# A graph-attention kernel: six mask pairs added by VectorE in PSUM instead of by accumulating DMA, and GpSimd's first-chunk adds issued ahead of its lifts

## What was changed

In chunks 1, 2 and 3 the tiles 0 to 3 (two pairs) are masked "by hand": their int8 masks are loaded to SBUF by a plain DMA, VectorE lifts each tile into PSUM banks 6 and 7, and a second VectorE instruction adds the mask and writes the tile to SBUF. These pairs no longer have an accumulating transfer, and GpSimd lifts none of these tiles; it takes tiles 14 and 26 of chunks 1 and 2 instead. VectorE lifts 5, 2 and 2 later tiles ahead of the four. The scaling of the first sum stands behind tile 3 of chunk 1 instead of tile 2. In chunk 0 VectorE does one take ahead of the shift and lifts tile 26 one take earlier, and GpSimd issues a pair's transfer ahead of its lifts of the pair after.

```diff
--- before.py
+++ after.py
@@ -71,12 +71,22 @@
     SCALE = 2.0 ** 53
     FAR = 3.0e38
     JOINED = CHUNKS - 1
+    HAND_PAIRS = {0: (), 1: tuple(range(2)), 2: tuple(range(2)), 3: tuple(range(2))}
+    HAND_TILES = 2 * 2
     POOL_TILES = {
         0: (27, 29, 31),
-        1: tuple(t for t in range(TILES) if t % 2 == 1),
-        2: tuple(t for t in range(TILES) if t % 2 == 1),
-        3: tuple(t for t in range(TILES) if t % 5 in (2, 4)),
+        1: tuple(t for t in range(HAND_TILES, TILES) if t % 2 == 1 or t in (14, 26)),
+        2: tuple(t for t in range(HAND_TILES, TILES) if t % 2 == 1 or t in (14, 26)),
+        3: tuple(t for t in range(HAND_TILES, TILES) if t % 5 in (2, 4)),
     }
+
+    VECTOR_AHEAD = {0: 0, 1: 5, 2: 2, 3: 2}
+    VECTOR_ORDER = {}
+    for c in range(CHUNKS):
+        hand = [2 * j + i for j in HAND_PAIRS[c] for i in range(2)]
+        own_tiles = [t for t in range(TILES) if t not in POOL_TILES[c] and t not in hand]
+        ahead = VECTOR_AHEAD[c]
+        VECTOR_ORDER[c] = own_tiles[:ahead] + hand + own_tiles[ahead:]
 
     mask_dram = nc.dram_tensor("mask_dram", [PAIRS, CHUNKS, P, 2, CHUNK], int8, kind="Internal").ap()
     x1_dram = nc.dram_tensor("x1_dram", [N, C], fp32, kind="Internal").ap()
@@ -150,8 +160,9 @@
 
     def lifts_by(engine, c, t):
 
-        there = sum(len(POOL_TILES[b]) for b in range(c)) + sum(e <= t for e in POOL_TILES[c])
-        return there if engine == "pool" else c * TILES + t + 1 - there
+        if engine == "pool":
+            return sum(len(POOL_TILES[b]) for b in range(c)) + sum(e <= t for e in POOL_TILES[c])
+        return sum(len(VECTOR_ORDER[b]) for b in range(c)) + VECTOR_ORDER[c].index(t) + 1
 
     def whole(g, k):
 
@@ -160,6 +171,10 @@
     def lows(g, k):
 
         return sum(not whole(h, i) for h in range(g + 1) for i in range(TILES if h < g else k + 1))
+
+    HANDS = [(c, j) for c in range(CHUNKS) for j in HAND_PAIRS[c]]
+    HAND_PLACES = (5, 6)
+    HAND_STEPS = {(c - 1, 14 + j) if j < 2 else (c, 3): h for h, (c, j) in enumerate(HANDS) if h > 1}
 
     def taken_after(task):
 
@@ -345,6 +360,8 @@
         lifted_pool = sem("lifted_pool")
         left_attended = sem("left_attended")
         mask_added = [sem(f"mask_added{j}") for j in range(PAIRS)]
+        hand_in = [sem(f"hand_in{i}") for i in range(len(HAND_PLACES))]
+        hand_masked = sem("hand_masked")
         probs_ready = sem("probs_ready")
         probs_used = sem("probs_used")
         rows_taken = sem("rows_taken")
@@ -401,6 +418,14 @@
                 if n == IN_FIRST:
                     sp.wait_ge(factor_used, 1)
                 sp.dma_start(pen_places[pen_place(n)], mask_dram[j, c, :, :, :]).then_inc(pens_in[pen_place(n)], 16)
+
+            def load_hand(h):
+                c, j = HANDS[h]
+                if h < len(HAND_PLACES):
+                    sp.wait_ge(nearest_turned, 2)
+                else:
+                    sp.wait_ge(hand_masked, 2 * (h - len(HAND_PLACES) + 1))
+                sp.dma_start(pen_places[HAND_PLACES[h % 2]], mask_dram[j, c, :, :, :]).then_inc(hand_in[h % 2], 16)
 
             def load_x(g):
                 sp.dma_start(x_rows[:, :, :], rows_of_group(x, g)).then_inc(xg_in, 16)
@@ -448,9 +473,13 @@
             n = load_many_pens(IN_FIRST - n)
             for i in range(2):
                 sp.wait_ge(x1_out[i], 16 * GROUPS // 2)
+            for h in range(2):
+                load_hand(h)
             load_x1(0)
             for c in range(1, CHUNKS):
                 for t in range(TILES):
+                    if (c, t) in HAND_STEPS:
+                        load_hand(HAND_STEPS[c, t])
                     if t in LATE_STEPS.get(c, ()):
                         n = load_many_pens(1)
                     if (c, t) == (1, 12):
@@ -525,7 +554,9 @@
                                         ALU.subtract).then_inc(lifted_pool, 1)
 
             def add_mask(c, j):
-                pool.wait_ge(lifted_vector, lifts_by("vector", c, 2 * j + 1))
+                for t in (2 * j, 2 * j + 1):
+                    if t not in POOL_TILES[c]:
+                        pool.wait_ge(lifted_vector, lifts_by("vector", c, t))
                 if lifts_by("pool", c, 2 * j + 1) > 0:
                     pool.wait_ge(lifted_pool, lifts_by("pool", c, 2 * j + 1))
                 pool.dma_start(score_pair(j), mask_dram[j, c, :, :, :].rearrange("p i n -> p (i n)"),
@@ -542,13 +573,17 @@
                     if g == GROUPS - 1 and k in EARLY_ADDS:
                         masks_written(1)
                         add_mask(0, EARLY_ADDS.index(k))
+            first_add = (1, HAND_TILES // 2)
             for c in range(CHUNKS):
                 masks_written(2 * c + 1)
                 for j in range(len(EARLY_ADDS) if c == 0 else 0, PAIRS):
+                    if c == 0 or (c, j) == first_add:
+                        add_mask(c, j)
                     for t in range(0 if j == 0 else 2 * j + 2, min(2 * j + 4, TILES)):
                         if t in POOL_TILES[c]:
                             lift(c, t)
-                    add_mask(c, j)
+                    if c > 0 and j not in HAND_PAIRS[c] and (c, j) != first_add:
+                        add_mask(c, j)
                     if c == 0 and j == 6:
                         invert(GROUPS - 1)
                     if 0 < c < JOINED and j in (9, 12):
@@ -762,6 +797,7 @@
 
             def turn_attended(i):
                 pe.wait_ge(shift_made, 2 + i // 2 + (1 if i // 2 < 3 else 0))
+                pe.wait_ge(hand_masked, HAND_TILES * min(i // 2 + 1, JOINED))
                 if i % 2 == 1:
                     pe.wait_ge(rows_taken, i)
                 turn_sum(GROUPS + i, sum_of(i))
@@ -924,7 +960,10 @@
 
             def exponent(c, t):
 
-                act.wait_ge(mask_added[t // 2], 16 * (c + 1))
+                if t // 2 in HAND_PAIRS[c]:
+                    act.wait_ge(hand_masked, 2 * HANDS.index((c, t // 2)) + t % 2 + 1)
+                else:
+                    act.wait_ge(mask_added[t // 2], 16 * sum(t // 2 not in HAND_PAIRS[b] for b in range(c + 1)))
                 nc.scalar.activation(score_tile(t), score_tile(t), ACT.Exp, bias=bias_dst[:, t:t + 1], scale=-SCALE)\
                     .then_inc(probs_ready, 1)
 
@@ -1137,8 +1176,12 @@
                 dve.wait_ge(dst_ready, t // G + 1)
                 dve.wait_ge(src_ready, 2 * c + 2)
                 dve.wait_ge(shift_made, 1 if early else c + 2)
+                by_hand = t // 2 in HAND_PAIRS[c]
+                if by_hand and (c, t) != (1, 0):
+                    dve.wait_ge(hand_masked, 2 * HANDS.index((c, t // 2)) + t % 2)
                 nc.vector.scalar_tensor_tensor(
-                    halves(score_tile(t)), halves(slope_src[:, c * CHUNK:(c + 1) * CHUNK]), slope_dst[:, t:t + 1],
+                    ps[:, 6:8, :] if by_hand else halves(score_tile(t)),
+                    halves(slope_src[:, c * CHUNK:(c + 1) * CHUNK]), slope_dst[:, t:t + 1],
                     first_shift if early else shift, ALU.min, ALU.add).then_inc(lifted_vector, 1)
 
             def find_least(turn, b):
@@ -1281,16 +1324,16 @@
             for b in range(2):
                 find_least(1, b)
             lifts(22, 23)
+            take_both(n + 2)
             dve.wait_ge(sumT_ready, GROUPS)
             for b in range(MASKS):
                 dve.wait_ge(mask_out[b], GROUPS * SLOTS // MASKS * 32)
             make_shift(0, 1)
-            lifts(24, 25)
-            take_both(n + 2)
+            lifts(24, 25, 26)
             take_both(n + 3)
             n += len(FIRST_TASKS)
             keep_shift(0)
-            lifts(26, 28)
+            lifts(28)
             for b in range(2):
                 find_least(2, b)
             nc.vector.tensor_tensor(first_shift, first_shift, shift, ALU.subtract).then_inc(shift_change, 1)
@@ -1298,6 +1341,14 @@
             make_shift(1, 2)
             keep_shift(1)
 
+            def add_pen(c, t):
+                h = HANDS.index((c, t // 2))
+                dve.wait_ge(hand_in[h % 2], 16 * (h // 2 + 1))
+                dve.wait_ge(lifted_vector, lifts_by("vector", c, t))
+                nc.vector.scalar_tensor_tensor(halves(score_tile(t)),
+                                               halves(pen_places[HAND_PLACES[h % 2]][:, t % 2, :]),
+                                               1.0, ps[:, 6:8, :], ALU.mult, ALU.add).then_inc(hand_masked, 1)
+
             def scale_first_sum():
                 dve.wait_ge(probs_used, EARLY)
                 dve.wait_ge(factor_made, 1)
@@ -1306,10 +1357,15 @@
 
             for c in range(1, CHUNKS):
                 finish = iter(())
+                lifted = 0
                 for t in range(TILES):
-                    if t not in POOL_TILES[c]:
-                        lift(c, t)
-                    if c == 1 and t == 2:
+                    upto = VECTOR_ORDER[c].index(t) + 1 if t in VECTOR_ORDER[c] else lifted
```

(6 more changed lines are left out.)

## The program it belongs to

```python
def _L0_gnn_ref(x, evals, evecs, t):                 # evecs is adj, 4096 x 4096, x is 4096 x 128
    coefs = jnp.exp(-evals * jnp.clip(t[0], 1e-08, None))[:, None]
    return jnp.einsum('nk,kc->nc', evecs, coefs * jnp.einsum('nk,nc->kc', evecs, x))

def _L1_gnn_ref(x, adj, W, a):
    Wh = x @ W
    e = jax.nn.leaky_relu((Wh @ a[:128])[:, None] + (Wh @ a[128:])[None, :], 0.2)
    mask = (adj > 0) | jnp.eye(N, dtype=bool)
    e = jnp.where(mask, e, NEG_INF)
    return jax.nn.softmax(e, axis=1) @ Wh

x = _layernorm(x + _L0_gnn_ref(x, L0_gnn_evals, adj, L0_gnn_t), axis=-1)
x = _layernorm(x + _L1_gnn_ref(x, adj, L1_gnn_W, L1_gnn_a), axis=-1)
```

## The kernel as it stood

| | |
|---|---|
| median of 3 runs | 799.46 us (799.23 to 799.52) |
| the profiled execution's own time | 800.43 us |
| its span | 797.7 us |
| TensorE, VectorE, ScalarE, GpSimd busy | 95%, 80%, 75%, 53% |
| mean granted clock of TensorE | 0.98 of full |
| queue of the accumulating mask transfers | 67.11 MB, 30.8% of 16 engines' span |

### One profiled run, no edit

One profiled execution on the slowest core, in us unless ns is written; L12 is line 12 of the kernel. 1 busy time (PEld: TensorE's weight loads), 2 busy tenths in 40 slices (PEclk: granted clock), 3 DMA queues, 4 the chain that ended last, 5 costly groups with the idle time before them and its releaser, 6 DMA issues. The chain is left out here.

```text
span 797.7 us, 10824 instructions
## 1 busy us (share of the span) xinstructions
PE 756.7 (95%) x3358; PEld 518.9 (65%) x3358; DVE 639.7 (80%) x879; ACT 601.1 (75%) x886; POOL 419.0 (53%) x296
## 2 busy tenths in 40 slices
PE   7999999999999999999999999999998598899995
PEld 5788888888888888888877656544443253354442
DVE  5999999998775776789889779899669988979703
ACT  6788888886878787777777756859976777888582
POOL 1000000003676676777877757831955879679901
PEclk9999999999999999999999999999999889989998
DMA  8999999996889898998979995997999999999993
GB/s 339 417 416 415 416 417 416 417 412 248 277 270 323 286 309 285 318 304 276 355 271 326 322 319 175 295 256 206 267 301 280 277 303 295 292 293 287 286 286 88
DMA packets 100517, 246.05 MB, mean 308 GB/s; under 512 B 5843, under 2 KB 59253, under 8 KB 84213
## 3 DMA queue, kind: packets, MB, share of 16 engines
q1 hardware_dynamic: 90912, 178.28, 61.6%
q0 software_dynamic: 9216, 67.11, 30.8%
q10 hardware_dynamic: 340, 0.08, 0.1%
HBM read 174.15 MB, written 20.97 MB: 245 GB/s over the span
## 5 line engine op out<-in xcount | busy, mean ns | idle before, releaser
L501 POOL TENSOR_SCALAR mask<-adjT_high 128x512 int8<-128x512 f32 x96 | 157.4, 1642 | 248.1 <-ACT adjT_high L956 247.9
L1035 DVE TENSOR_TENSOR adjT_low<-ps,adjT_high 128x512 fp32r<-128x512 f32 x192 | 128.7, 686 | 52.6 <-ACT adjT_high L956 51.7
L1035 DVE TENSOR_TENSOR split_low<-work,split_high 128x1024 fp32r<-128x1024 f32 (+1 forms) x129 | 155.8, 1216 | 16.0 <-ACT split_high L837 4.6
L727 PEld LDWEIGHTS ps<-ident,work 128*128 128x128 f32 x1024 | 126.6, 140 | 52.3 <-issue 30.1
L837 ACT ACTIVATE split_high<-work 128x1024 fp32r<-128x1024 f32 x127 | 133.7, 1061 | 32.6 <-PE ps L578 23.1
L727 PE MATMUL ps<-ident,work 128*128 128x128 f32 x1024 | 152.9, 272 | 0.0
L956 ACT ACTIVATE adjT_high<-ps 128x512 fp32r<-128x512 f32 x192 | 113.1, 597 | 49.1 <-PE ps L727 44.1
L758 PE MATMUL ps<-work,values 128*128 128x512 f32 x256 | 115.1, 601 | 5.5 <-ACT work L928 5.5
L758 PE MATMUL ps<-late_rows,values 128*128 128x512 f32 x256 | 116.4, 611 | 2.7 <-ACT late_rows L928 2.7
L578 PE MATMUL ps<-split_high,adjT_high 128*128 128x512 f32 x256 | 100.2, 391 | 4.9 <-DVE split_low L1035 4.9
L578 PE MATMUL ps<-split_high,adjT_low 128*128 128x512 f32 x256 | 99.7, 389 | 0.0
(11 more groups left out here) (116 smaller groups left out, 1195.3 us busy)
## 6 DMA issues: line engine op xcount, KB each, us to landing
work<-in_adj SPq DMA_DIRECT2D x32, 2048.0 KB, 9.7
work<-in_adj SPq DMA_DIRECT2D x63, 1024.0 KB, 12.9
work<-mask_dram POOLq DMA_DIRECT2D x32, 1024.0 KB, 10.0
late_rows<-mask_dram POOLq DMA_DIRECT2D x32, 1024.0 KB, 10.0
mask_dram<-mask SPq DMA_DIRECT2D x64, 256.0 KB, 3.5
turned_pens<-mask_dram SPq DMA_DIRECT2D x34, 256.0 KB, 4.4
pens<-mask_dram SPq DMA_DIRECT2D x30, 256.0 KB, 5.2
x_rows<-in_x SPq DMA_DIRECT2D x32, 64.0 KB, 10.0
```

Source lines behind the costliest of these rows:

```text
L501: nc.gpsimd.tensor_scalar(mask[:, batch % MASKS, first:first + GW], turned_part(g, k), 0.0, None, ALU.is_le).then_inc(masks_pool, 1)
L727: mm = nc.tensor.transpose(ps[:, k % 4, u * P:(u + 1) * P], work[:, s, c:c + P], ident[:, :])
L1035: return nc.vector.tensor_tensor(low, whole, high.bitcast(fp32), ALU.subtract)
```

## Timing with the edit

The edit hardly moved the run time (+0.36%).

The change made the kernel slower: 803.14 us against 799.81 us in the same runs, a ratio of 1.0036 (95% interval 1.0024 to 1.0047), or +2.9 us by the ratio. The forecast was 796.0 us.

What follows compares the result with a forecast made beforehand. The prediction took VectorE's work up to the last take of the nearest masks as the bound; chunk 1's 6 us fewer and chunk 2's 6 us back left 3.5 us of VectorE's waiting: 799.5 - 3.5 = 796.0 us, range 791.0 to 800.3.

Steps and rivals of the forecast that it cites:

- Where VectorE is the bound: Up to the last take of the nearest masks: the end follows TensorE getting past its wait there, at 698.9 us.
- Just in time: Start of chunk 1: 9 lifts and 4 adds, about 16.3 us from 565.7, end with the scaling near 583; VectorE waited until 584.0.
- Chunk 1, 6 us fewer: Chunk 1 behind the point where VectorE had waited until 584.0 us: 5 lifts fewer, 6 us.
- Chunk 2, 6 us back: Chunk 2 ahead of its last take: one lift and four adds more on VectorE, 6 us back.
- the 3.5 us that it gave back: Between chunk 1's start and the last take: VectorE's own waiting for spreading minima and for sums, 5 us, 3.5 given back.
- Behind the last take, nothing: From 700 us on TensorE never waits; chunk 3 is TensorE's, its hand tiles ready about 1 us ahead; no gain counted.
- The sum: Whole kernel: 799.5 - 3.5 = 796.0 us, with the last take at about 695.4 us.
- My way to the other side: First sum's scaling 3 us late behind four adds awaiting loads, chunk 2's 6 us back in full: 802 us; slower given 0.18.

## Review

### Why the prediction was wrong

**What set the time.** The kernel became 0.36% slower because a load was chained to an instruction that the change moved. VectorE searches the masks of coming chunks for each row's nearest column (its takes), and the masks that it needs behind the join of chunk 0's sums, the late ones, are loaded by SP. In their first two places they lie over the shift that the scaling of the first sum still reads; so their load waits for the scaling. The change put the scaling behind the four hand tiles of chunk 1: it ended at 584.6 us instead of 571.5, the load was issued at 584.67, and its data came 6.83 us later. VectorE, which sets the pace up to the last nearest mask, stood still for 5.09 us. With the scaling put ahead of the hand tiles, and all else as changed, the wait was gone, the trace 4.9 us shorter from chunk 1's start to the end, and the kernel took 796.93 us, less than the one before (ratio 0.9959). With the scaling left late and only the load freed from it, by other places for the masks, the same stretch was 3.9 us shorter than the change's (203.0 against 206.9), the time 798.56 us and the ratio 0.9985. In the original kernel, with only that load made to wait until chunk 0's products were done, it took 806.4 us, 0.8% more.

**Where VectorE is the bound: right.** I said that the end follows the moment at which TensorE passes its wait for the last take. With the load made late in the original kernel, VectorE stood for 6.8 us at chunk 1's start and the rest grew by 7.3 us by the trace, 6.4 by the ratio; and the 5 us that VectorE gained there with the scaling early came out at the end.

**"Just in time": the step that failed.** I counted the 9 lifts, the 4 adds and the scaling, found that they end near 583 us where TensorE needs the rescaled sum at 584, and took the step as free. The count was near (the scaling ended at 584.6, 1.6 us later than counted), and TensorE indeed did not wait. But I looked at one reader of the scaling's signal only. The other one is the queue that loads the late masks, and a transfer needs its time behind the signal: with 14 us between the signal and the first late take in the kernel before, VectorE never waited for it. But the trace of that kernel had the numbers: the load landed 8.4 us after its issue, so a signal more than 5.6 us later than before had to cost, and the change moved it by 13. In the sum this term stood at nothing; it measured 5.09 us. By the Trainium skill, page "DMA: Bandwidth & Descriptors", section "Anatomy of one DMA — SWDGE (gpsimd) path", one DMA on that path takes about 2.0 us plus its bytes over 436 GB/s. For 256 KB that gives an estimate of 2.6 us. This load is of the other path and ran beside a row of accumulating transfers that took 85% of the DMA engines' time; the trace of the change has 5.7 to 7.1 us for the loads issued from 584 to 600 us, and the measurement decides.

**Chunk 1, 6 us fewer.** I forecast that VectorE would have 6 us less to do behind the join in chunk 1. With the load in time, the stretch from chunk 1's first product to the spread of the minima was 4.6 us shorter (49.7 against 54.3), not 6; with the wait 0.4 longer. The five lifts are gone as forecast; where the other 1.4 us went was not followed.

**Chunk 2, 6 us back.** I forecast 6 us of added work ahead of the last take. The stretch grew by 4.2 us (64.9 against 60.7). In the kernel before, VectorE waited there 2.7 us for TensorE's sums; the added work of 6.3 us first used that up, which leaves 3.6. For the same reason taking chunk 2's hand tiles out again gave 2.4 us in time and not 6: VectorE then waited for the sums for 3.9 us. The forecast had this waiting among the 3.5 us that it gave back.

**Behind the last take, nothing.** The forecast counted no gain there, and had TensorE never waiting from 700 us on. The traces have 2.2 us less. Of these 0.9 lie behind the spread of chunk 3's minima (79.6 against 80.5 us): TensorE had waited 0.48 us for an exponential near 781 us in the kernel before, and 1.2 us in both other kernels without hand tiles in chunk 3 (81.3 and 81.5 us for the stretch); in all five with them there is no such wait. The other 1.2 lie right behind the last take, where TensorE's clock in the trace before was low for longer than in most; they are luck of the trace.

**The sum.** With its load in time the change gains 3.3 us by the ratio and 2.5 by the trace, near the 3.5 of the forecast, but in part by luck. The 3.5 us were to come by the last take; there the trace gained only 0.4 (114.7 against 115.1 us), the two terms of 6 us being 4.6 and 4.2, and the rest of the trace's gain came behind it. The change as made carries 5 us more. My way to the other side named a late scaling and loads of the hand masks, at 802 us. That time was near the 803.1 measured, but the reason was neither: TensorE did not wait for the scaling, and no hand mask came late.

**What stays open.** Whether the six removed transfers helped by themselves was not tried apart. The DMA engines were full in the attention before and not after (0.83 in two stretches of 40 us); with the scaling early these stretches had 0.89 and 0.88. Why the same load landed after 8.4 us in one kernel and after 6.8 in another is open as well.

### What to carry to other kernels

When an instruction is moved later into idle time, list everything that waits for its signal, buffers shared through overlaid memory above all, and give each transfer behind it the time to landing that the trace shows under load (here 6.8 to 8.4 us for the load that mattered, and up to 20 for others of its size), not only the compute that follows. Idle time of the pacing engine can be filled, but the release of a buffer belongs at its front: here the same work in the same gap gave 0.36% more or 0.41% less, by where one instruction of 1.2 us stood in it. And compare traces from a mark just ahead of the change: their starts differed by up to 2.6 us, as much as the effect.

### What the runs showed of the hardware

Landing times of plain 256 KB loads beside accumulating transfers differed widely, and not in the order of the accumulating queue's share of the DMA engines' time from 570 to 592 us. In the kernel before (share 90.2%) four loads issued within 1.4 us landed after 8.4, 12.4, 16.2 and 20.1 us. In the change (85.4%) the four issued from 584.67 us took 6.8 to 7.1 us, with the load alone made late (96.4%) they took 8.1 to 8.5, and with the scaling early (87.5%) 5.0 to 5.8. The rows of the first two (the x3 counts one load more, issued at 588.4 us):

```profile
q0 software_dynamic: 747, 5.46, 90.2%
turned_pens<-mask_dram SPq DMA_DIRECT2D x3, 256.0 KB, 8.4
pens<-mask_dram SPq DMA_DIRECT2D x2, 256.0 KB, 18.2
...
q0 software_dynamic: 708, 5.14, 85.4%
turned_pens<-mask_dram SPq DMA_DIRECT2D x2, 256.0 KB, 6.9
pens<-mask_dram SPq DMA_DIRECT2D x2, 256.0 KB, 7.0
```

By the Trainium skill, page "DMA: Bandwidth & Descriptors", section "Queues, rings and completion order", each DMA engine goes round between the queues that have work, a packet at a time. These landings show that such a load is served while the accumulating ones run, but no trace here shows the order of the packets.

TensorE's clock fell to half speed (granted 0.50, the 1.2 GHz level) behind its wait for the last take in every trace, but for how long did not go with the wait. Over the 4 us behind it the mean was 0.50 after waits of 3.04, 3.60 and 3.97 us, 0.57 after 3.03 and 3.04, 0.65 after 3.13, and 0.58 and 0.66 after 4.11 and 4.15. From the last turning to the spread of the next minima TensorE took 8.7 to 9.0 us in the three traces at 0.50 and 7.4 to 7.8 in the five others, which is some 1 to 1.5 us that a comparison of two single traces can gain or lose.
